# Four graph layers in one kernel: the loads of the scatter stage move to GpSimd's queue, in larger pieces

**Trace summary.** How to read it: one execution, slowest core, us unless ns; L and a number is a source line. 1 busy time by engine, 2 the same in 40 slices (tenths; PEclk the granted TensorE clock), 3 DMA queues, 4 the chain that set the end, 5 groups by cost and what they waited for, 6 DMA issues and landing times. The chain is left out here.

```text
span 1477.9 us, 24751 instructions
## 1 busy us (share of the span) xinstructions
PE 1377.3 (93%) x6924; PEld 934.5 (63%) x6925; DVE 867.4 (59%) x2485; ACT 497.3 (34%) x1279; POOL 889.1 (60%) x927
## 2 busy tenths in 40 slices
PE   4888899999999999999999959999999979999999
PEld 1787788888884433344694846666666655686565
DVE  8777755555555668766424317988888855411111
ACT  7000000000006777773422225555554546311100
POOL 5777777777777777777777765777777730000000
PEclk9989999999999999999999978999999989999999
DMA  4678789888885552223201111222222240000000
GB/s 162 200 224 233 235 290 309 255 243 264 259 257 151 154 157 77 74 78 107 55 25 26 40 52 52 64 64 73 66 73 67 73 94 1 29 1 28 7 29 36
DMA packets 104170, 173.00 MB, mean 117 GB/s; under 512 B 20155, under 2 KB 54128, under 8 KB 104080
## 3 DMA queue, kind: packets, MB, share of 16 engines
q0 software_dynamic: 42832, 103.15, 23.7%
q10 hardware_dynamic: 27790, 39.30, 8.7%
q1 hardware_dynamic: 33458, 29.39, 6.4%
HBM read 153.74 MB, written 18.02 MB: 116 GB/s over the span
## 5 line engine op out<-in xcount | busy, mean ns | idle before, releaser
L900 POOL DMA_INDIRECT slots<-att,idx_s x313 | 315.1, 1007 | 103.4 <-issue 94.3
L874 POOL DMA_INDIRECT gath<-h_rows,idx x313 | 302.4, 966 | 95.4 <-issue 63.9
L1008 PEld LDWEIGHTS ps<-spread,gath 128*128 128x128 f32 x2504 | 307.9, 197 | 73.4 <-issue 43.7
L1008 PE MATMUL ps<-spread,gath 128*128 128x96 f32 x2504 | 313.9, 281 | 24.5 <-DMA gath<-h_rows,idx 15.5
L1030 PE MATMUL ps<-base_t,z 128*128 128x512 f32 (+1 forms) x640 | 322.0, 614 | 0.0
L930 POOL DMA_INDIRECT u<-u_rows,at x219 | 215.9, 986 | 66.7 <-issue 64.3
L1550 DVE TENSOR_TENSOR z<-z,ps 128x384 f32 x313 | 172.4, 551 | 101.0 <-PE ps L1008 89.6
L1221 PE MATMUL ps<-msg,hot 128*128 128x256 f32 x648 | 161.3, 392 | 19.3 <-DVE msg L1919 18.0
L1221 PEld LDWEIGHTS ps<-msg,hot 128*128 128x128 f32 x648 | 118.9, 191 | 80.0 <-DVE msg L1919 58.4
L610 ACT ACTIVATE z<-ps 128x512 f32<-128x512 f32 x5 | 3.0, 597 | 411.1 <-PE ps L1030 410.2
L1727 DVE TENSOR_TENSOR cnt<-cnt,ps 128x120 f32 x313 | 88.2, 282 | 64.4 <-PE ps L1328 51.7
(11 more groups left out here) (296 smaller groups left out, 1824.4 us busy)
## 6 DMA issues: line engine op xcount, KB each, us to landing
base_t<-in_bases_dram ACTq DMA_DIRECT2D x116, 256.0 KB
slots<-att SPq DMA_DIRECT2D x21, 256.0 KB, 4.7
at<-slots SPq DMA_DIRECT2D x21, 256.0 KB, 2.7
att<-in_attr_dram SPq DMA_DIRECT2D x79, 64.0 KB
gath<-h_rows,idx POOLq DMA_INDIRECT x313, 4.3
slots<-att,idx_s POOLq DMA_INDIRECT x313
u<-u_rows,at POOLq DMA_INDIRECT x219, 2.5
z<-in_x_dram SPq DMA_DIRECT2D x9, 256.0 KB, 5.1
```

The lines of the kernel that those rows point to most:

```text
L874: nc.gpsimd.indirect_dma_start(out=gath[:, c % RING, :], out_offset=None, in_=h_rows, in_offset=bass.IndirectOffsetOnAxis(ap=idx[:, par, c ...
L900: nc.gpsimd.indirect_dma_start(out=slots, out_offset=bass.IndirectOffsetOnAxis(ap=idx_s[0:r, turn_of, c:c + 1], axis=0), in_=att_of[slot][ ...
L1008: last = mm(bank[:, k * SPREAD:(k + 1) * SPREAD], gath[:, h_slot, k * P:(k + 1) * P], s_of.rearrange("p b d -> p (b d)"), start=True, stop ...
```

**Starting point.**

| what | value |
|---|---|
| time, median of 3 runs | 1478.82 us (1475.31 to 1484.33) |
| the profiled execution's own time | 1479.69 us |
| its span in the profile | 1477.9 us |
| TensorE (PE) busy | 1377.3 us, 93% |
| VectorE (DVE) busy | 867.4 us, 59% |
| ScalarE (ACT) busy | 497.3 us, 34% |
| GpSimd (POOL) busy | 889.1 us, 60% |
| scatter stage, first to last scatter's start | 440.6 to 863.3 us |

**Reference program.**

```python
n = x.shape[0]
...
s = hs[idx_j]
v = hv[idx_j]
ys = Yr_ij[:, 0]
yv = Yr_ij[:, 1:4]
...
h = ssp(f_ij @ W1 + b1)
Wij = (h @ W2 + b2) * rcut_ij[:, None]
...
agg = jax.ops.segment_sum(edge.reshape(edge.shape[0], -1), idx_i, num_segments=n).reshape(n, F, 16)
```

**Patch.** GpSimd issues the loads itself, between its scatters, eight chunks (1 KB for each of the 128 partitions) at a time. The first slot is the whole tile `att`; the second is a stretch of the tile `z`, which is free once the products of the first two node blocks have ended (`half_pe`). A slot is loaded when half of the other slot's eight scatters have been issued. The loop's first two laps are now written out, as the first load of the second slot has no earlier scatters to wait for.

```diff
-        att_of = [att[:, 0, :, :], att[:, 1, :, :]]
+        att_of = [att[:, :, :, :].rearrange("p q c w -> p (q c w)"), z[:, 3, 6, 0:2 * QUAD * ROW]]
...
-        ATT_DONE = [16 * len([t for t in range(REAL_CHUNKS) if t // QUAD % ATTS == slot]) for slot in range(ATTS)]
+        ATT_DONE = [16 * len([t for t in range(REAL_CHUNKS) if t // OCT % ATTS == slot]) for slot in range(ATTS)]
...
+        def attributes(queue, lap, slot):
+
+            queue.dma_start(att_of[slot], attr[:, bass.ds((lap * ATTS + slot) * OCT, OCT), :].rearrange("p c w -> p (c w)"))\
+                .then_inc(ld_att[slot], 16)
...
             sp.wait_ge(st_zero, 16 * FILLS)
-
-            def attributes(g, slot, lap):
-                after(sp, st_att[slot], 16 * QUAD * lap)
-                sp.dma_start(att_of[slot], attr[:, bass.ds(g * QUAD, QUAD), :]).then_inc(ld_att[slot], 16)
-
-            def attribute_lap(i):
-                for slot in range(ATTS):
-                    attributes(ATTS * i + slot, slot, i)
-
-            steps(sp, REAL_QUADS // ATTS, 1, 0, attribute_lap)
-            for g in range(REAL_QUADS // ATTS * ATTS, REAL_QUADS):
-                attributes(g, g % ATTS, g // ATTS)
...
                     for c in range(chunks):
-                        slot, r = c // QUAD % ATTS, P if chunks == 2 * OCT or c < chunks - 1 else TAIL
-                        if c % QUAD == 0:
-                            loaded = in_reg(pool, i * 32 + c // OCT * 16 + 16)
+                        slot, r = c // OCT, P if chunks == 2 * OCT or c < chunks - 1 else TAIL
+                        if c % OCT == 0:
+                            loaded = in_reg(pool, i * 16 + 16)
                             pool.wait_ge(rank_ok, 1)
                             pool.wait_ge(ld_att[slot], loaded)
                         if c == OCT and chunks == 2 * OCT:
                             copy_slots((i + 1) * 2 * OCT, 1 - turn_of)
+                        if c == QUAD:
+                            scattered = in_reg(pool, i * OCT * 16)
+                            pool.wait_ge(half_pe, 2)
+                            after(pool, st_att[1], scattered)
+                            attributes(nc.gpsimd, i, 1)
+                        if c == OCT + QUAD:
+                            scattered = in_reg(pool, (i + 1) * OCT * 16)
+                            pool.wait_ge(half_pe, 2)
+                            pool.wait_ge(st_att[0], scattered)
+                            attributes(nc.gpsimd, i + 1, 0)
                         nc.gpsimd.indirect_dma_start(
                             out=slots, out_offset=bass.IndirectOffsetOnAxis(
                                 ap=idx_s[0:r, turn_of, c:c + 1], axis=0),
-                            in_=att_of[slot][0:r, c % QUAD, :], in_offset=None).then_inc(st_att[slot], 16)
+                            in_=att_of[slot][0:r, c % OCT * ROW:(c % OCT + 1) * ROW], in_offset=None).then_inc(st_att[slot], 16)
 
                 laps = REAL_CHUNKS // (2 * OCT)
                 copy_slots(0, 0)
-                with pool.Fori(0, laps // 2) as i:
+                attributes(nc.gpsimd, 0, 0)
+                for turn_of in range(2):
+                    scatter_lap(turn_of, turn_of)
+                with pool.Fori(1, laps // 2) as i:
                     for turn_of in range(2):
                         scatter_lap(i * 2 + turn_of, turn_of)
                 scatter_lap(laps - 1, 0)
```

**Predicted.** The prediction took GpSimd's own instruction stream in the scatter stage to bound the kernel: 45 us for loads + 3 for the first load - 10 for shorter waits = 38 us more, so 1517 us, range 1493 to 1531 us.

**Outcome.** The edit cost 1.0% of the run time.

| what | before | after |
|---|---|---|
| time, median of 10 runs | 1478.46 us | 1494.33 us |
| ratio, with its 95% interval | 1 | 1.0101 (1.0082 to 1.0119) |
| span of the profiled execution | 1477.9 us | 1490.5 us |
| index copy ahead of the first scatter begins | 439.36 us | 439.60 us |
| last scatter ends (start and duration added) | 864.23 us | 877.76 us |

What follows compares the result with a forecast made beforehand.

Steps and rivals of the forecast that it cites:

- GpSimd's stream is the limit, and the end of the stage moves the end of the kernel one to one: Scatter stage: GpSimd's instructions bound it; its end moves the kernel's end almost one to one, an earlier end capped at some 18 us.
- A load costs GpSimd 0.9 to 1.27 us, 45 us for all 40: Loads in GpSimd's scatter stage: each costs its issue plus a 0.30 us gap; 36 to 51 us in all, likeliest 45.
- The low end of the forecast: Loads on GpSimd: a plain address pattern may be somewhat cheaper than an indirect one, 0.6 us, or 0.9 with the gap.
- a price by rows: GpSimd transfers: time goes with rows, not bytes, as gathers and scatters of 128 rows took 966 and 969 ns.
- Deeper loads give back about 10 us, the late first load takes about 3: Scatter stage: fewer attribute waits (8.1 us before) and index-copy waits save 10 us; the first load, not issued ahead, adds some 3.
- No further term: Scatter stage: the sum held only the 40 loads, the first load and the waits given back: 45 + 3 - 10 us.
- The sum: Whole kernel: 45 + 3 - 10 = 38 us more, giving 1517 us.
- The other side: Strongest case against: loads cost hardly more than the 0.30 us gap, saved waits pay 12 us of issue; no separate chance given.

**Why the prediction was right in direction and too high.**

The main cause of the slowdown is that GpSimd, whose stream sets the end of the scatter stage, issues 40 loads that the sync engine issued before. They take 23.2 us of its time; some 10 us of that come back, from shorter waits and gaps and from scatters that took 2.6 us less, and the rest reaches the end of the kernel. With the loads handed back to the sync engine, at the same size and in the same slots, the kernel took 0.992 of the time before (0.990 to 0.995) in place of 1.010; with twice as many loads on GpSimd, and the same bytes, 1.026.

- *GpSimd's stream is the limit, and the end of the stage moves the end of the kernel one to one.* Right. Between the first transpose of the returned attributes and the end of the kernel lie 609.8 us before and 608.9 us after, and 608 to 611 us in the three other kernels that ran, whose stages ended up to 49 us apart.
- *A load costs GpSimd 0.9 to 1.27 us, 45 us for all 40.* This step failed: the term was about twice too large. A load took 0.58 us and all of them 23.2 us. Two things went into the error. First, 0.30 us of gap was added to each load, 12 us in all, although a gap stands only ahead of the indirect instruction: in the timeline after, a load starts where the scatter ahead of it ends, and GpSimd's idle time that issue ended in front of scatters went from 94.3 us to 90.3 us, with no more gaps than there were scatters. Second, the price of the instruction was taken from indirect transfers of 128 rows (966 and 969 ns), on the reading that it goes with the rows. The low end of the forecast put 0.6 us in its place, which no row of the trace before gave, and which came near. With 64 rows in place of 128 a plain load still took 0.57 us. The trace before already spoke against a price by rows: the last scatter has only 64 rows, and took 0.90 us, where one of 128 rows took 0.97:

```profile
863.33 0.90 POOL L900 DMA_INDIRECT slots<-att,idx_s  x1 [0.30 <-issue]
```

  Why an indirect transfer takes longer than a plain one stays open.
- *Deeper loads give back about 10 us, the late first load takes about 3.* Right in size. The first load, issued in the stage and no longer ahead of it, kept the first scatter waiting for 3.5 us. The other idle time ahead of scatters that issue did not end, and the index copies, came to 9.0 us less; 3.5 - 9.0 = -5.5 us, where the forecast had -7. With the loads on the sync engine, eight chunks each, GpSimd waited for attributes 1.8 us in all, where it had waited 9.8 us before (8.1 ahead of scatters, 1.7 ahead of index copies).
- *No further term.* The forecast named none, and there were three: 2.2 us of idle time ahead of loads, 4.0 us less of gaps that issue ended, 2.6 us less of busy scatters. They sum to -4.4 us by chance, as far as the runs show: the shorter scatters come mostly from one that no longer ran beside a long clear on VectorE, and what ended the long gaps is not shown.
- *The sum.* 45 - 7 = 38 us was forecast; 23.2 - 5.5 - 4.4 = 13.3 us is what the stage grew by, and the median grew by 15.9 us, to 1494.33 us, at the bottom of the forecast's range. That the range of 1493 to 1531 us holds it is owed to its margin: with the lowest price of the forecast, 0.9 us a load, the sum is 36 - 7 = 29 us, or 1508 us. The direction is clear of noise (0.8 to 1.2% slower); whether it is by more than 1%, to which the forecast gave 0.82, the runs leave open.
- *The other side: if a load costs hardly more than the 0.30 us gap, the time stays near 1480 us.* It costs 0.58 us, twice that. Still, this case was nearer to the truth than the sum was.

The Trainium skill, "DMA: Bandwidth & Descriptors", section "SWDGE vs HWDGE vs iDMA", says that the transfers which GpSimd issues, direct and indirect, have their descriptors computed in software on GpSimd, while those of SP and ScalarE are made by hardware. The trace agrees in where the time stands: the loads are in GpSimd's busy rows with 0.58 us each, and on the sync engine only in its queue, with 0.33 us. The same page, section "Anatomy of one DMA", calls the descriptor generation small and says that many descriptors can be emitted before the added cost shows up. For the plain loads the runs agree (0.57 us with 64 rows, 0.58 us with 128), which speaks against the forecast's price by rows. Small it was not in this stage: 0.58 us for each load, whatever part of it the descriptors are, came to 23.2 us.

**What to carry to other kernels.**

A load issued from GpSimd was paid for here in GpSimd's own time, by the instruction; when its stream is the limit, leave plain loads to an engine that idles, and make them few and large. A change that has two parts is worth taking apart: here the larger loads, with their slots, gained 0.8% alone, and the change of queue took more than twice that. Before a price is said to go with rows, look for a row of the trace with another number of them. Price a new instruction from a row of its own kind, and see in the timeline whether a gap belongs to the instruction that you add or to the one that stands there already.

**What was not expected of the hardware.**

- The same GpSimd queue runs a plain load of 128 rows in 0.58 us without a gap ahead of it, and an indirect transfer of 128 rows in 0.97 us with 0.30 us ahead of it: 0.58 against 1.27 us.
- Single scatters take up to four times the usual 0.97 us. In the kernel before, this one ran beside a long clear on VectorE, and ended 1.0 us behind it (timeline of all engines, 446 to 453 us):

```profile
446.97 3.77 POOL L900 DMA_INDIRECT slots<-att,idx_s  x1 [0.30 <-issue]
...
447.03 2.69 DVE L1714 MEMSET cnt<- 128x3160 f32 x1 [1.20 <-issue]
```

  In the kernel after, the same clear runs from 448.39 to 451.08 us, while GpSimd waits 1.44 us for the second slot to come free (`half_pe`) and issues a plain load; that load took its usual 0.57 us beside the clear, and no scatter was stretched there. This accounts for most of the 2.6 us by which the scatters of the kernel after are shorter. In the three other kernels that ran, a scatter met the clear again and took 3.58 to 3.79 us, and each ended 1.0 us behind it. That the clear holds the scatter up was read from the traces, not tested by itself.
- TensorE's granted clock fell in the wait, but a wait seven times as long shows hardly more cost behind it. With every load split in two of four chunks, TensorE stood still for 58.9 us and went on at 911.45 us; with the loads on the sync engine it stood still for 8.0 us and went on at 862.15 us. Windows of the first of these kernels (length, then busy time of each engine, granted clock, DMA share, GB/s):

```profile
864.00:900.00 36.00, 0.00 (x0) 0.00 (x0) 0.00 (x0) 0.00 (x0) 28.51 (x33) 0.50 0.09 22
910.00:915.00 5.00, 3.55 (x11) 2.97 (x12) 0.00 (x0) 0.60 (x1) 2.21 (x3) 0.50 0.31 112
920.00:930.00 10.00, 10.00 (x52) 7.69 (x52) 2.65 (x10) 6.49 (x15) 5.44 (x6) 1.00 0.18 52
```

  And of the second:

```profile
860.00:865.00 5.00, 2.85 (x9) 2.46 (x10) 0.00 (x0) 0.60 (x1) 1.81 (x2) 0.50 0.41 118
870.00:880.00 10.00, 10.00 (x55) 7.83 (x55) 3.16 (x11) 6.33 (x14) 5.81 (x7) 1.00 0.18 53
```

  0.50 is 1.2 of 2.4 GHz. In both kernels TensorE came back at 0.50 and had 1.00 in the last window shown, from 8 to 9 us behind its return on. From its return to the end the kernels took 610.0 and 607.7 us, a difference of 2.3 us.
